# Warm-up products in small groups between the head's steps, and new step tables, in an eight-core audio tower

## The diff under test

In the TensorE table the head's warm-ups are cut into other groups and put between other steps: 145 products into `s_bank` in 9 groups become 124 in 12, 74 into `c_bank` in 7 groups become 91 in 8. In the tail 43 products in 4 groups become 14 in 3. All five tables have a new order, and the order of the general steps gives other banks to many of them. No step of the computation is added or left out, and the code of the steps is the same. The head and the end of the tail, with "..." for what lies between:

```diff
 PE_STEPS = """
-warm@0.27 warm@0.2 xq@0.0 conv@0.0 spread_bn@0.0 warm@0.4 turn_heads@0.0 warm@0.36 turn_head_peaks@0.0 warm@0.20
-spread_heads@0.0 xq@1.0 warm@0.12 xt1@0.0 conv@1.0 warm@0.12 warm@0.22 z@0.0 z@0.1 z@0.2 warm@0.10 z@0.3 max@0.0
-max@0.1 warm@1.12 warm@1.6 max@0.2 turn_wo@0.0 warm@1.5 max@0.3 warm@1.14 max@0.4 warm@1.24 shift@0.0 warm@1.4 max@0.5
-warm@1.9 scores@0.0 fold_model@0.0 max@0.6 scores@0.1 ctx@0.0 max@0.7 scores@0.2 xt1@1.0 max@0.8 shift@0.1 scores@0.3
...
-e1@0.2 rh@1.0 e2@0.0 e1@1.0 rl@1.0 e2@0.2 xt3@2.0 o@0.0 xt2@3.0 o@0.1 e1@1.1 hid@3.0 warm@2.20 o@0.2 o@0.3 zl@2.0
-warm@2.7 vl@2.0 gate@3.0 y@3.0 y@3.1 y@3.2 y@3.3 e1@1.2 lg@2.0 lg@2.1 lg@2.2 e2@1.0 e2@1.2 warm@2.4 lg@2.3 warm@2.12
-av@2.0 o@1.0 xt3@3.0 o@1.1 zl@3.0 vl@3.0 o@1.2 lg@3.0 lg@3.1 xt4@2.0 o@1.3 rh@2.0 lg@3.2 e1@2.0 lg@3.3 rl@2.0 e1@2.1
+warm@0.27 xq@0.0 warm@0.7 conv@0.0 warm@0.2 spread_bn@0.0 warm@0.2 turn_heads@0.0 warm@0.13 turn_head_peaks@0.0
+warm@0.24 spread_heads@0.0 warm@0.5 xq@1.0 warm@0.20 xt1@0.0 warm@0.5 conv@1.0 warm@0.12 z@0.0 warm@0.5 z@0.1 z@0.2
+warm@0.2 z@0.3 max@0.0 max@0.1 warm@1.7 turn_wo@0.0 warm@1.16 max@0.2 warm@1.13 max@0.3 warm@1.13 max@0.4 warm@1.13
+shift@0.0 warm@1.15 max@0.5 scores@0.0 fold_model@0.0 warm@1.11 max@0.6 warm@1.3 scores@0.1 ctx@0.0 max@0.7 scores@0.2
+ctx@0.1 shift@0.1 xt1@1.0 scores@0.3 max@0.8 ctx@0.2 scores@0.4 turn_weight_peaks@0.0 max@0.9 ctx@0.3
...
+vo@3.0 sums@3.0 vo@3.1 y@2.3 e1@0.0 vo@3.2 vo@3.3 e1@0.1 xt4@1.0 e1@0.2 e2@0.0 rh@1.0 e2@0.2 warm@2.5 rl@1.0 e1@1.0
+xt3@2.0 o@0.0 xt2@3.0 o@0.1 hid@3.0 o@0.2 e1@1.1 o@0.3 zl@2.0 e1@1.2 warm@2.4 vl@2.0 gate@3.0 y@3.0 y@3.1 y@3.2 y@3.3
+lg@2.0 warm@2.5 lg@2.1 lg@2.2 e2@1.0 e2@1.2 lg@2.3 av@2.0 xt3@3.0 o@1.0 zl@3.0 o@1.1 o@1.2 vl@3.0 lg@3.0 lg@3.1 o@1.3
 """
 DVE_STEPS = """
-clear@0.0 signs@0.0 kernel_signs@0.0 bn_pair@0.0 heads_first@0.0 conv@0.0 moments1@0.0 heads_peak@0.0 centre1@0.0
-heads_tops@0.0 parts1@0.0 heads_split@0.0 conv@1.0 heads_split@0.1 moments1@1.0 centre1@1.0 max@0.0 max@0.1 max@0.2
-max@0.3 max@0.4 wo_turned@0.0 shift_row@0.0 max@0.5 max@0.6 parts1@1.0 max@0.7 max@0.8 weight_peaks@0.0 max@0.9
...
+clear@0.0 signs@0.0 kernel_signs@0.0 bn_pair@0.0 heads_first@0.0 conv@0.0 heads_peak@0.0 moments1@0.0 centre1@0.0
+heads_tops@0.0 parts1@0.0 heads_split@0.0 heads_split@0.1 conv@1.0 moments1@1.0 centre1@1.0 max@0.0 max@0.1 max@0.2
+max@0.3 max@0.4 shift_row@0.0 wo_turned@0.0 max@0.5 parts1@1.0 max@0.6 max@0.7 weight_peaks@0.0 max@0.8
...
 ACT_STEPS = """
-z_whole@1.0 z_whole@1.1 shift@0.2 z@1.2 exp@0.7 z_whole@1.2 exp@0.8 context@0.1 exp@0.9 z@1.3 z_whole@1.3 shift@0.3
...
+z_whole@1.0 z@1.2 shift@0.2 exp@0.7 z_whole@1.1 z_whole@1.2 exp@0.8 z@1.3 context@0.1 exp@0.9 shift@0.3 z_whole@1.3
...
 POOL_STEPS = """
-consts@0.0 signs@1.0 root1@0.0 z_low@0.0 z_low@0.1 signs@2.0 z_low@0.2 z_low@0.3 vo_first@0.0 root1@1.0 z_low@1.0
...
+consts@0.0 signs@1.0 root1@0.0 root1@1.0 z_low@0.0 z_low@0.1 z_low@0.2 signs@2.0 z_low@0.3 z_low@1.0 split_rows@0.0
...
 SP_STEPS = """
-stack@0.0 stack@0.1 stack@0.2 stack@0.3 shift@0.1 sums@0.0 shift@0.2 stack@1.0 shift@0.3 stack@1.1 shift@1.0 sums@0.1
...
+stack@0.0 stack@0.1 stack@0.2 stack@0.3 shift@0.1 shift@0.2 stack@1.0 rows@0.0 shift@0.3 sums@0.0 stack@1.1 shift@1.0
...
```

More of the change, by code:

```diff
@@ L99 @@
 PE_STEPS = """
-warm@0.27 warm@0.2 xq@0.0 conv@0.0 spread_bn@0.0 warm@0.4 turn_heads@0.0 warm@0.36 turn_head_peaks@0.0 warm@0.20
-spread_heads@0.0 xq@1.0 warm@0.12 xt1@0.0 conv@1.0 warm@0.12 warm@0.22 z@0.0 z@0.1 z@0.2 warm@0.10 z@0.3 max@0.0
-max@0.1 warm@1.12 warm@1.6 max@0.2 turn_wo@0.0 warm@1.5 max@0.3 warm@1.14 max@0.4 warm@1.24 shift@0.0 warm@1.4 max@0.5
-warm@1.9 scores@0.0 fold_model@0.0 max@0.6 scores@0.1 ctx@0.0 max@0.7 scores@0.2 xt1@1.0 max@0.8 shift@0.1 scores@0.3
-ctx@0.1 ctx@0.2 scores@0.4 max@0.9 ctx@0.3 turn_weight_peaks@0.0 scores@0.5 max@0.10 spread_weights@0.0 z@1.0
@@ L105 @@
[L105 to L124, removed]
@@ L125 @@
-e1@0.2 rh@1.0 e2@0.0 e1@1.0 rl@1.0 e2@0.2 xt3@2.0 o@0.0 xt2@3.0 o@0.1 e1@1.1 hid@3.0 warm@2.20 o@0.2 o@0.3 zl@2.0
-warm@2.7 vl@2.0 gate@3.0 y@3.0 y@3.1 y@3.2 y@3.3 e1@1.2 lg@2.0 lg@2.1 lg@2.2 e2@1.0 e2@1.2 warm@2.4 lg@2.3 warm@2.12
-av@2.0 o@1.0 xt3@3.0 o@1.1 zl@3.0 vl@3.0 o@1.2 lg@3.0 lg@3.1 xt4@2.0 o@1.3 rh@2.0 lg@3.2 e1@2.0 lg@3.3 rl@2.0 e1@2.1
-e1@2.2 av@3.0 e2@2.0 e2@2.2 o@2.0 o@2.1 xt4@3.0 o@2.2 rh@3.0 e1@3.0 e1@3.1 o@2.3 rl@3.0 e1@3.2 e2@3.0 e2@3.2 ol@3.0
-ol@3.1 ol@3.2 osum@3.1
+warm@0.27 xq@0.0 warm@0.7 conv@0.0 warm@0.2 spread_bn@0.0 warm@0.2 turn_heads@0.0 warm@0.13 turn_head_peaks@0.0
@@ new lines @@
+warm@0.24 spread_heads@0.0 warm@0.5 xq@1.0 warm@0.20 xt1@0.0 warm@0.5 conv@1.0 warm@0.12 z@0.0 warm@0.5 z@0.1 z@0.2
+warm@0.2 z@0.3 max@0.0 max@0.1 warm@1.7 turn_wo@0.0 warm@1.16 max@0.2 warm@1.13 max@0.3 warm@1.13 max@0.4 warm@1.13
+shift@0.0 warm@1.15 max@0.5 scores@0.0 fold_model@0.0 warm@1.11 max@0.6 warm@1.3 scores@0.1 ctx@0.0 max@0.7 scores@0.2
+ctx@0.1 shift@0.1 xt1@1.0 scores@0.3 max@0.8 ctx@0.2 scores@0.4 turn_weight_peaks@0.0 max@0.9 ctx@0.3
+spread_weights@0.0 max@0.10 scores@0.5 z@1.0 z@1.1 max@0.11 scores@0.6 ctx@0.4 ctx@0.5 z@1.2 scores@0.7 max@0.12
@@ new lines @@
+shift@0.2 ctx@0.6 max@0.13 ctx@0.7 scores@0.8 max@0.14 xq@2.0 z@1.3 max@0.15 scores@0.9 ctx@0.8 shift@0.3 max@1.0
+scores@0.10 ctx@0.9 max@1.1 scores@0.11 ctx@0.10 max@1.2 scores@0.12 ctx@0.11 max@1.3 scores@0.13 ctx@0.12 shift@1.0
+max@1.4 scores@0.14 ctx@0.13 max@1.5 scores@0.15 ctx@0.14 max@1.6 scores@1.0 ctx@0.15 max@1.7 scores@1.1 ctx@1.0
+vo@0.0 sums@0.0 scores@1.2 max@1.8 vo@0.1 shift@1.1 vo@0.2 max@1.9 scores@1.3 conv@2.0 vo@0.3 scores@1.4 max@1.10
+ctx@1.1 ctx@1.2 scores@1.5 max@1.11 ctx@1.3 scores@1.6 shift@1.2 ctx@1.4 ctx@1.5 scores@1.7 ctx@1.6 xt2@0.0 scores@1.8
@@ new lines @@
+ctx@1.7 max@1.12 scores@1.9 hid@0.0 max@1.13 ctx@1.8 ctx@1.9 xt1@2.0 max@1.14 scores@1.10 xq@3.0 z@2.0 z@2.1 gate@0.0
+y@0.0 y@0.1 z@2.2 max@1.15 ctx@1.10 y@0.2 z@2.3 shift@1.3 scores@1.11 max@2.0 y@0.3 max@2.1 scores@1.12 ctx@1.11
+max@2.2 scores@1.13 ctx@1.12 max@2.3 scores@1.14 ctx@1.13 shift@2.0 max@2.4 scores@1.15 ctx@1.14 max@2.5 ctx@1.15
+scores@2.0 max@2.6 vo@1.0 scores@2.1 max@2.7 sums@1.0 vo@1.1 ctx@2.0 scores@2.2 max@2.8 shift@2.1 vo@1.2 scores@2.3
+max@2.9 xt3@0.0 vo@1.3 max@2.10 scores@2.4 conv@3.0 zl@0.0 vl@0.0 max@2.11 scores@2.5 ctx@2.1 ctx@2.2 ctx@2.3
@@ new lines @@
+scores@2.6 max@2.12 shift@2.2 lg@0.0 lg@0.1 scores@2.7 ctx@2.4 ctx@2.5 xt1@3.0 lg@0.2 lg@0.3 scores@2.8 ctx@2.6 z@3.0
+z@3.1 scores@2.9 max@2.13 av@0.0 xt2@1.0 ctx@2.7 max@2.14 scores@2.10 hid@1.0 z@3.2 max@2.15 ctx@2.8 ctx@2.9 ctx@2.10
+shift@2.3 z@3.3 max@3.0 scores@2.11 gate@1.0 y@1.0 max@3.1 ctx@2.11 scores@2.12 max@3.2 y@1.1 xt4@0.0 max@3.3
+scores@2.13 ctx@2.12 max@3.4 scores@2.14 y@1.2 shift@3.0 rh@0.0 max@3.5 scores@2.15 y@1.3 max@3.6 scores@3.0 ctx@2.13
+ctx@2.14 max@3.7 scores@3.1 ctx@2.15 shift@3.1 max@3.8 scores@3.2 ctx@3.0 ctx@3.1 max@3.9 scores@3.3 rl@0.0 sums@2.0
@@ new lines @@
+max@3.10 scores@3.4 ctx@3.2 ctx@3.3 max@3.11 scores@3.5 xt3@1.0 vo@2.0 vo@2.1 scores@3.6 max@3.12 shift@3.2 vo@2.2
+vo@2.3 zl@1.0 scores@3.7 ctx@3.4 max@3.13 scores@3.8 ctx@3.5 max@3.14 scores@3.9 vl@1.0 ctx@3.6 scores@3.10 max@3.15
+ctx@3.7 scores@3.11 shift@3.3 lg@1.0 ctx@3.8 xt2@2.0 lg@1.1 lg@1.2 lg@1.3 scores@3.12 hid@2.0 ctx@3.9 ctx@3.10
+ctx@3.11 scores@3.13 av@1.0 ctx@3.12 gate@2.0 scores@3.14 y@2.0 y@2.1 scores@3.15 ctx@3.13 ctx@3.14 ctx@3.15 y@2.2
+vo@3.0 sums@3.0 vo@3.1 y@2.3 e1@0.0 vo@3.2 vo@3.3 e1@0.1 xt4@1.0 e1@0.2 e2@0.0 rh@1.0 e2@0.2 warm@2.5 rl@1.0 e1@1.0
@@ L130 @@
+xt3@2.0 o@0.0 xt2@3.0 o@0.1 hid@3.0 o@0.2 e1@1.1 o@0.3 zl@2.0 e1@1.2 warm@2.4 vl@2.0 gate@3.0 y@3.0 y@3.1 y@3.2 y@3.3
+lg@2.0 warm@2.5 lg@2.1 lg@2.2 e2@1.0 e2@1.2 lg@2.3 av@2.0 xt3@3.0 o@1.0 zl@3.0 o@1.1 o@1.2 vl@3.0 lg@3.0 lg@3.1 o@1.3
+xt4@2.0 lg@3.2 rh@2.0 e1@2.0 e1@2.1 lg@3.3 rl@2.0 av@3.0 e1@2.2 e2@2.0 e2@2.2 o@2.0 o@2.1 xt4@3.0 o@2.2 rh@3.0 e1@3.0
+e1@3.1 o@2.3 rl@3.0 e1@3.2 e2@3.0 e2@3.2 ol@3.0 ol@3.1 ol@3.2 osum@3.1
 """
 DVE_STEPS = """
-clear@0.0 signs@0.0 kernel_signs@0.0 bn_pair@0.0 heads_first@0.0 conv@0.0 moments1@0.0 heads_peak@0.0 centre1@0.0
@@ L133 @@
-heads_tops@0.0 parts1@0.0 heads_split@0.0 conv@1.0 heads_split@0.1 moments1@1.0 centre1@1.0 max@0.0 max@0.1 max@0.2
-max@0.3 max@0.4 wo_turned@0.0 shift_row@0.0 max@0.5 max@0.6 parts1@1.0 max@0.7 max@0.8 weight_peaks@0.0 max@0.9
-weight_tops@0.0 max@0.10 weight_scales@0.0 max@0.11 max@0.12 max@0.13 max@0.14 max@0.15 max@1.0 max@1.1 max@1.2
-max@1.3 max@1.4 max@1.5 max@1.6 causal_scales@0.0 max@1.7 sums@0.0 vo@0.0 max@1.8 vo@0.1 max@1.9 vo@0.2 max@1.10
-vo@0.3 max@1.11 moments2@0.0 centre2@0.0 conv@2.0 moments1@2.0 parts2@0.0 centre1@2.0 parts1@2.0 max@1.12 max@1.13
@@ L138 @@
[L138 to L147, removed]
@@ L148 @@
-moments3@3.0 lg@2.1 lg@2.2 centre3@3.0 lg@2.3 parts3@3.0 av@2.0 moments4@2.0 o@1.0 centre4@2.0 o@1.1 zl@3.0 parts4@2.0
-vl@3.0 lg@3.0 o@1.2 lg@3.1 o@1.3 lg@3.2 rl@2.0 lg@3.3 route@2.0 av@3.0 moments4@3.0 centre4@3.0 route_end@2.0
```

(39 more changed lines are left out.)

20 lines of the change are left out of this document (13 added, 7 removed).

## What the kernel has to compute

```python
# x: (32, 512, 128) float32; result (32, 510, 64)
h = tok(x)                        # sign(x) * sign(kernel), 3 taps, then batch norm
h = h + attn0(layernorm(h))       # 8 heads, r = 32, softmax over 510 keys, VO per head
h = h + ffn0(layernorm(h))        # gelu(x W1 + b1), 8 experts, top 1, weighted
h = h + attn1(layernorm(h))       # relu of causal logits / row count, then v and Wo
h = h + ffn1(layernorm(h))        # router MLP, 6 experts of 3 layers, top 2, weighted
```

## Where the time went without the edit

| | us |
|---|---|
| time, median of 3 runs | 264.91 (264.80 to 264.96) |
| profiled execution, its own time | 264.37 |
| its span, slowest core | 262.6 (261.8 to 262.6 over the cores) |
| TensorE busy | 248.8 (95%) |
| VectorE busy | 215.2 (82%) |
| ScalarE busy | 158.4 (60%) |
| GpSimd busy | 135.1 (51%) |

### One profiled run, no edit

The page is one execution under the profiler, slowest core; times in us unless marked ns, Lnnn a source line. Parts: engine busy times, 40 slices in busy tenths (PEclk is TensorE's granted clock), DMA queues, the critical chain, the costliest instruction groups (busy, mean ns, idle before and its releaser), DMA issues.

```text
span 262.6 us, 5573 instructions; the slowest of 8 cores (261.8 to 262.6 us)
## 1 busy us (share of the span) xinstructions
PE 248.8 (95%) x1924; PEld 120.3 (46%) x1924; DVE 215.2 (82%) x559; ACT 158.4 (60%) x233; POOL 135.1 (51%) x258
## 2 busy tenths in 40 slices
...
GB/s 119 254 107 128 113 3 11 52 63 62 1 64 0 2 63 61 61 62 2 1 66 57 5 120 2 2 0 4 2 0 3 1 2 15 5 4 22 0 15 25
DMA packets 12040, 10.37 MB, mean 40 GB/s; under 512 B 4398, under 2 KB 11246, under 8 KB 11886
## 3 DMA queue, kind: packets, MB, share of 16 engines
...
HBM read 3.12 MB, written 0.52 MB: 14 GB/s over the span
## 4 chain that ended last, share of the span: by engine, by line
PE 65%; DVE 21%; POOL 6%; issue 6%; ACT 1%; DVEq 0%; POOLq 0%
PE c_bank L1680 19%; PE g_bank L1487 17%; PE s_bank L1664 11%; PE m_bank L1487 8%; DVE shift L1269 3%; PE s_bank L1512 2%; PE c_bank L1512 1%; DVE part_sum L1297 1%; DVE ln_stats L1199 1%; DVE xn L1230 1%; DVE hid_lo L1311 1%; DVE ln_parts L1234 1%; POOL o_tmp L833 1%; DVE shift_wide L1269 1%; PE g_bank L1758 1%
## 5 line engine op out<-in xcount | busy, mean ns | idle before, releaser
L957 ACT ACTIVATE probs<-s_bank,exp_scale 128x1024 f32<-128x1024 f32 x64 | 71.4, 1116 | 37.9 <-PE s_bank L1664 32.1
L1269 DVE TENSOR_REDUCE shift<-m_bank 128x2 f16<-128x1020 f32 x60 | 73.3, 1221 | 17.8 <-PE m_bank L1487 16.9
L1680 PE MATMUL c_bank<-probs,xn 128*64 128x512 f32 (+1 forms) x256 | 64.8, 609 | 0.0
L824 POOL TENSOR_TENSOR z_all<-z_whole,z_all 128x512 f16<-128x512 f32 x16 | 18.5, 1172 | 35.2 <-ACT z_whole L922 35.2
L806 POOL TENSOR_TENSOR ln_r<-ln_var,minus_half 128x4 f32<-128x4 f32 x16 | 17.2, 1078 | 30.6 <-DVE ln_var L1204 30.4
L1680 PEld LDWEIGHTS c_bank<-probs,xn 128*64 128x64 f32 (+1 forms) x256 | 14.6, 135 | 27.9 <-issue 25.6
L1664 PE MATMUL s_bank<-q_both,k_twice 64*128 64x512 f16 x128 | 24.8, 384 | 0.6 <-ACT probs L957 0.6
L1664 PE MATMUL s_bank<-q_shift,k_one 64*128 64x512 f16 x128 | 24.3, 376 | 0.0
L1487 PE MATMUL m_bank<-k_twice,q_both 64*128 64x510 f16 x112 | 21.6, 381 | 1.1 <-DVE shift L1269 0.8
L830 POOL TENSOR_TENSOR y_tmp<-y_tmp 128x256 f32<-128x256 f32 x14 | 10.1, 724 | 21.3 <-DVE y_tmp L1344 21.2
L830 POOL TENSOR_TENSOR vo_tmp<-vo_tmp 128x256 f32<-128x256 f32 x14 | 10.2, 727 | 15.8 <-DVE vo_tmp L1289 15.8
...
## 6 DMA issues: line engine op xcount, KB each, us to landing
...
```

Of the source, the lines that this page charges most:

```text
L824: g.tensor_tensor(z_all[:, k, 1, :], z_whole[k % 2][:], z_all[:, k, 0, :], ALU.subtract).then_inc(heads_lo_in.sem, 1)
L957: a.activation(probs[m % PROBS][:], s_pair[:], ACT.Exp, scale=exp_scale[:, of:of + 1]).then_inc(probs_ready.sem, 1)
L1269: v.tensor_reduce(to, max_banks(b, m)[:, :, 0:T], axis=AX, op=ALU.max, negate=True).then_inc(max_ready.sem, 1)
L1680: last = t_.matmul(c_bank[s * D:(s + 1) * D, :], xn1[b % 2][0:keys, j, :], probs[q % PROBS][0:keys, s, :], start=j == 0, stop=j == NB - 1, ...
```

## Forecast, written ahead of the run

VectorE sets the pace to 28 us, TensorE is full from 60 to 200 us, then a VectorE and GpSimd chain. Gains 0.5 + 0.1 + 0.4 = 1.0 us take 264.9 to 263.9 us, range 262.4 to 265.9.

## Timing with the edit

The edit hardly moved the run time (+0.42%).

The changed kernel takes 266.04 us (median of 5 runs, 265.78 to 266.11) against 264.91 us before: ratio 1.0042, 95% interval 1.0027 to 1.0057. It is slower, and each of its five runs is slower than each of the five of the kernel before measured with them (264.67 to 265.02). Executions in which the cores of a whole die ran longer at a lower clock are left out of all times and counts here. The prediction of 263.9 us and its range up to 265.9 us missed it.

A forecast was written before the change was run, and what follows sets the result against it.

The forecast's parts named there:

- The tail: After 200 us: 29 fewer warm-ups free some 1.6 us of TensorE, but VectorE sets the pace; 0.4 us gain counted.
- The other side: Fast TensorE level late or lost near the end, or a wait in the middle: about 266.3 us; slower 0.18.
- The stretches behind the head: 20 to 60 us: 0.1 us gain counted, after 17 more warm-ups; 60 to 200 us: almost nothing, TensorE being busy.
- The head: Kernel start: two fewer early warm-ups give 0.23 us, VectorE's 0.50 us wait goes; 0.7 us at most, 0.5 us counted.
- The sum: Whole kernel: gains of 0.5, 0.1 and 0.4 us add to 1.0 us, from 264.9 to 263.9 us.
- Two readings of the trace: TensorE busy 99.5% or more from 60 to 200 us; first x transposes start at 4.84 us, 0.23 us to gain.

## Looking back

### Why the prediction was wrong

The main cause: in the changed kernel TensorE waits 1.38 us for VectorE ahead of the late product of attention and values of the third sequence, does 1 us of narrow products, and waits 0.53 us again. On some cores the granted clock then falls to half for about 3.4 us between 231 and 236 us (two cores in the trace; 19 of 40 core spans in five runs by their mean clock of 0.991 or 0.992), and those cores end at 263.1 to 264.3 us where the others end at 261.4 to 262.6 us. The slowest core sets the time, so each of the five runs pays. With 12 warm-up products put back into the first wait alone the kernel took 264.48 us instead of 266.04 us and no core fell; with the second wait alone taken away, by one swap of two steps and no product added, it took 264.67 us. With the same 12 products placed 12 us earlier it still took 265.84 us. (The kernel before took 264.91 us beside the 266.04, 264.84 beside the 264.48 and the 265.84, and 264.95 beside the 264.67.)

- **The tail, counted as a gain of 0.4 us for less waiting behind TensorE.** This is the step that failed. Measured from the softmax sums of the last sequence to the end, the tail did get shorter on cores whose clock held, 63.2 to 63.4 us against 63.7 to 64.0, about what was counted; but on a fallen core it takes 64.5 to 64.6 us, and the time is that core's. The sum had no term for the clock. Of the 29 warm-ups saved, 12 stood in a wait for VectorE: leaving them out saved nothing (with them back the tail takes 63.3 to 63.4 us), and it helped to expose the clock. The loss is 266.04 - 264.48 = 1.56 us by the medians. What made the tail of the other cores shorter, the new order or the other 17, no run separates.
- **The other side, named in one sentence at 266.3 us: the fast level lost in the tail because fewer products keep the engine busy.** The measured 266.04 us is that case, given too small a chance (slower: 0.18). Its reason was only half right. Fewer products were not enough: the kernel before without the same 12 had a wait of 1.51 us, no fall, and took 264.94 us, as before. It took the new order as well, which put a waiting step behind the short product. The cost was 1.2 us by the spans in one execution: a fallen core began the attention product 0.35 us behind an undisturbed one and ended 1.5 us behind it.
- **The stretches behind the head, where a new order was to give almost nothing and 0.1 us was counted for 20 to 60 us.** This went wrong by more than any other term that all cores share. From the first row maximum to the softmax sums of the last sequence every core takes 1.2 to 1.5 us more than before (180.1 to 180.4 against 178.9 us). About half of it is lost by 30 us: TensorE waits 0.93 us for a copy of the keys and runs 11 warm-ups, 0.72 us, ahead of the seventh row-maximum product, and of the lead of 0.68 us only 0.07 us is left at the eighth row maximum. Where the rest goes was not followed; TensorE is busy 39.50 and 39.36 us of the two stretches from 80 to 160 us, where it was busy 39.67 and 39.86. This is read from the two traces; it wasn't tried by itself.
- **The head, counted as 0.5 us for two fewer early warm-ups and a wait of 0.50 us for the turned head peaks.** The size at the first row maximum came near, 0.68 us on the same core (19.03 instead of 19.71 us) and 0.95 us by the median of the eight cores, but by luck: the reason was another. The wait for the peaks did go (it was 0.50 us on the slowest core only, 0.19 us on six of the eight), but VectorE then waited 0.79 us for GpSimd's inverse root of the layer norm, and just ahead of the first row maximum it was 0.13 us later than before. With the new warm-up groups and VectorE order put into the old kernel the first row maximum came at 19.04 to 20.24 us, no earlier than before (19.08 to 19.78). What the traces show in its place is a small VectorE step that took 0.98 us before, beside GpSimd's long products, and 0.17 us after, when GpSimd's new order had moved them behind it. That this order is the cause is read from the traces of eight kernels; it was not changed by itself. The head alone took 264.46 us against 264.84 us, a gain of 0.13%; that a smaller spread between cores is the reason is argued from the traces, not shown.
- **The sum.** On an undisturbed core the head is 0.7 us earlier, the body 1.2 us longer and the tail 0.6 us shorter, so that it ends as before (at most 262.5 and 262.6 us in the profiled executions). What is left is the fall of the clock. Even with the fall mended, the change gained 0.36 us (264.48 against 264.84) and not the 1.0 us of the sum, and no more than its head alone.
- **Two readings of the trace were off, and changed little.** TensorE is not busy 99.5% or more in every stretch from 60 us on: 39.67 of 40 us is 99.2%. And the first transposes of x start at 4.63 us in the kernel before, not at 4.84; with two warm-ups fewer they start at 4.50, so 0.13 us were there to gain where 0.23 us were counted.

The Trainium skill (TensorE: Matmul & The Clock Gate, Part 1: The HAM clock gate) says that the gate has only two ratios, half and full. The windows agree: 0.50 in the middle of the fall, 1.00 on both sides. The Trainium skill, on the same page under "HAM oscillation — how this bites in real kernels", tells of a kernel in which waits between bursts of products put the clock back each time; here two waits of 1.38 and 0.53 us with a short product between them do so, on some cores.

For the head, the Trainium skill (GPSIMD Engine Reference, Specifications) says that GpSimd shares its SBUF interfaces with VectorE and contends with VectorE instructions that have two SBUF inputs or run in a 2-port perf mode. The step stretched from 0.42 to 1.39 us in the old kernel with the new head has two such inputs, and GpSimd's products ran beside it; the trace agrees. In the kernel before it was the step ahead of it, with one tensor input, that took 0.98 us; no run here shows which of the two conditions it met, if any.

What stays open: why only some cores fall. In one execution cores fell that reached the attention product at 229.91 and 230.69 us, and cores that reached it at 229.82, 230.34 and 230.42 us, with the same waits, did not. Also open is whether the two waits would bring the fall in the old order: the kernel before without the 12 products and with the swapped steps had a wait of 1.51 to 1.53 us, but the swapped step was ready there, so that no second wait came.
